# State-space layer with a mixture of experts: halved y products, a skip addition on GpSimd, x1 normalised a step later

### What is the reference?

```python
zxbcdt = u @ in_proj_w                      # z, xBC, dt
conv = sum(xp[:, i:i + L, :] * cw[i] for i in range(4)) + conv_bias
xBC = conv * sigmoid(conv)                  # x (8 heads x 64), B (128), C (128)
y, _ = _ssd(x * dt[..., None], A * dt, Bm, Cm, CHUNK)
y = y + D_param[None, None, :, None] * x    # the skip connection
y = y * (z * sigmoid(z))                    # the gate
y = y * rsqrt(mean(y * y) + EPS) * norm_weight
x1 = layernorm(u + y @ out_proj_w)
...
out = layernorm(x1 + p_max * expert(x1))    # best of 8 experts for each row
```

### What was edited?

The y product of each head is made as two matmuls of 64 stationary columns, each with its own 64 output rows. VectorE's taps wait for the one earlier tap of their own tile, no longer for the last tap of the whole group. The addition of the skip connection goes from VectorE to GpSimd. VectorE's gate product stands behind the state addition and the copy of the logits. The normalisation of x1 stood at the end of step t for chunk t-4; it stands in the next step now, for chunk t-5, behind the second group of taps. TensorE's and ScalarE's orders are as before.

```diff
@@ -443,6 +443,10 @@
 
                     wait(pool, q_s, c - 1)
                     pool.tensor_tensor(sdec[p], state[p], heads(cd_all, c), ALU.mult).then_inc(q_sd, 1)
+
+                    wait(pool, q_yv, 4 * c + 2)
+                    wait(pool, q_xd, c + 1)
+                    pool.tensor_tensor(y[p], y[p], xD[p], ALU.add).then_inc(q_yv, 1)
                 c, p = t - 3, 1 - par
                 if on(c):
 
@@ -645,7 +649,9 @@
                     wait(pe, q_xdt, c + 1)
                     edge(pe, q_yv, c, 4 * (c - 1) + 2)
                     for h in range(NH):
-                        pe.matmul(bank[5][:, h * HD:(h + 1) * HD], em[p][:, h, :], xdt[p][:, h, :], start=True, stop=True)
+                        for lo in range(0, P, HD):
+                            pe.matmul(bank[5][lo:lo + HD, h * HD:(h + 1) * HD], em[p][:, h, lo:lo + HD], xdt[p][:, h, :],
+                                      start=True, stop=True)
                     wait(pe, q_s, c - 1)
                     pe.matmul(bank[6][:, :], xs[p][:, XD_TILES + 1, :], state[p].rearrange("p h d -> p (h d)"),
                               start=True, stop=True).then_inc(q_y, 1)
@@ -996,9 +1002,9 @@
 
                     wait(dve, q_tap, 2 * c + n + 1)
                     for k in range(HALO):
-                        if k:
-                            wait(dve, q_conv, CONV * c + CONV // 2 * n + BANK_TILES * k)
                         for m in range(BANK_TILES * n, BANK_TILES * (n + 1)):
+                            if k:
+                                wait(dve, q_conv, CONV * c + CONV // 2 * n + BANK_TILES * (k - 1) + m % BANK_TILES + 1)
                             dve.scalar_tensor_tensor(out=cv[p][:, m, :], in0=conv_in(m, k, P),
                                                      scalar=cw_sb[:, m, k:k + 1], in1=cv[p][:, m, :], op0=ALU.mult,
                                                      op1=ALU.add).then_inc(q_conv, 1)
@@ -1019,6 +1025,12 @@
                                           cbm[p].unsqueeze(1).broadcast_to([P, 4, P]), ALU.mult).then_inc(q_m, 1)
                 if on(t):
                     taps(t, par, 1)
+                r, p = t - 5, 1 - par
+                if on(r):
+
+                    wait(dve, q_rstd, 2 * r + 2)
+                    dve.tensor_scalar(u_res[p], u_res[p], mv[p][:, 0:1], rstd[:, p:p + 1], ALU.subtract,
+                                      ALU.mult).then_inc(q_x1, 1)
                 c, p = t - 1, 1 - par
                 if on(c):
 
@@ -1050,21 +1062,12 @@
 
                     wait(dve, q_r, 3 * r + 1)
                     dve.bn_stats(bst[p], u_res[p]).then_inc(q_r, 1)
-                if on(c):
-                    wait(dve, q_yv, 4 * c + 2)
-                    wait(dve, q_xd, c + 1)
-                    dve.tensor_tensor(y[p], y[p], xD[p], ALU.add).then_inc(q_yv, 1)
                 if on(r):
                     wait(dve, q_r, 3 * r + 2)
                     wait(dve, q_rstd, 2 * (r - 1))
                     settled(dve, s_dve_turns)
                     dve.bn_aggr(mv[p], bst[p]).then_inc(q_r, 1)
                 if on(c):
-                    wait(dve, q_yv, 4 * c + 3)
-                    wait(dve, q_silz, c + 1)
-                    dve.tensor_tensor(y[p].rearrange("p h d -> p (h d)"), y[p].rearrange("p h d -> p (h d)"), zs[p],
-                                      ALU.mult).then_inc(q_yv, 1)
-
                     wait(dve, q_st, c + 1)
                     wait(dve, q_sd, c + 1)
                     dve.tensor_tensor(state[p], bank[4][:, :].rearrange("p (h d) -> p h d", h=NH), sdec[p],
@@ -1073,11 +1076,11 @@
                     wait(dve, q_lg, t - 5)
                     dve.tensor_copy(logits[:, bass.ds(t - 6, 1), :].rearrange("p o e -> p (o e)"), bank[3][:, D:D + NE]
                                     ).then_inc(q_lge, 1)
-                if on(r):
-
-                    wait(dve, q_rstd, 2 * r + 2)
-                    dve.tensor_scalar(u_res[p], u_res[p], mv[p][:, 0:1], rstd[:, p:p + 1], ALU.subtract,
-                                      ALU.mult).then_inc(q_x1, 1)
+                if on(c):
+                    wait(dve, q_yv, 4 * c + 3)
+                    wait(dve, q_silz, c + 1)
+                    dve.tensor_tensor(y[p].rearrange("p h d -> p (h d)"), y[p].rearrange("p h d -> p (h d)"), zs[p],
+                                      ALU.mult).then_inc(q_yv, 1)
 
             mamba_steps(dve, step, 0)
 
```

### What did one profiled run look like?

How to read it: one execution, slowest core, us unless ns; L and a number is a source line. 1 busy time by engine, 2 the same in 40 slices (tenths; PEclk the granted TensorE clock), 3 DMA queues, 4 the chain that set the end, 5 groups by cost and what they waited for, 6 DMA issues and landing times.

```text
span 827.6 us, 15998 instructions
## 1 busy us (share of the span) xinstructions
PE 755.3 (91%) x4712; PEld 627.6 (76%) x4712; DVE 538.3 (65%) x1418; ACT 443.9 (54%) x1065; POOL 416.8 (50%) x471
## 2 busy tenths in 40 slices
PE   6967999999999999999999843699999999999993
PEld 3555778777787877778777632599999999999993
DVE  0367999988989898898989739434444444444441
ACT  3447887877778777787777420133333333333330
POOL 0016667667576665756667413434444444444332
PEclk9979999999999999999999965599999999999997
DMA  5545610101101010000100072101101111111100
GB/s 145 180 157 185 212 34 26 40 20 38 32 25 37 20 38 27 30 32 25 38 25 20 26 280 102 39 26 39 32 31 36 40 38 39 39 34 27 39 8 1
DMA packets 35107, 46.83 MB, mean 57 GB/s; under 512 B 5133, under 2 KB 30225, under 8 KB 34930
## 3 DMA queue, kind: packets, MB, share of 16 engines
q1 hardware_dynamic: 20818, 20.12, 8.0%
q10 hardware_dynamic: 10496, 16.78, 5.8%
q0 software_dynamic: 3744, 9.31, 3.8%
HBM read 37.80 MB, written 9.31 MB: 57 GB/s over the span
## 4 chain that ended last, share of the span: by engine, by line
PE 52%; DVE 6%; issue 3%; ACTq 1%; POOL 1%; DMA 0%; DVEq 0%; ACT 0%; POOLq 0%
PE bank L755 17%; PE bank L767 16%; PE bank L626 3%; PE bank L648 3%; PE bank L595 2%; PE bank L650 2%; PE bank L686 2%; DVE arena L1002 1%; PE bank L744 1%; PE bank L636 1%; PE bank L709 1%; PE bank L665 1%; ACTq L851 1%; PE bank L577 1%; PE bank L700 1%
## 5 line engine op out<-in xcount | busy, mean ns | idle before, releaser
L1002 DVE SCALAR_TENSOR_TENSOR arena<-bank,arena 128x128 f32<-128x128 f32 x576 | 166.2, 345 | 12.3 <-ACT arena L814 6.5
L755 PE MATMUL bank<-arena 128*128 128x128 f32 x1248 | 148.0, 277 | 0.3 <-issue 0.3
L439 POOL TENSOR_TENSOR one_pass<-arena 128x1024 fp32r<-128x1024 f32 x64 | 120.1, 1898 | 50.4 <-DVE arena L989 50.4
L755 PEld LDWEIGHTS bank<-arena 128*128 128x128 f32 x1248 | 144.7, 194 | 0.7 <-issue 0.6
L767 PE MATMUL bank<-arena 128*128 x624 | 141.0, 379 | 0.0
L937 ACT ACTIVATE arena<-bank,arena 128x128 f32<-128x128 f32 x312 | 89.2, 369 | 84.8 <-PE bank L755 84.8
L767 PEld LDWEIGHTS bank<-arena 128*128 128x128 f32 x624 | 115.6, 190 | 14.1
L595 PEld LDWEIGHTS bank<-arena 128*128 128x128 f32 x768 | 93.8, 194 | 19.9 <-issue 13.9
L595 PE MATMUL bank<-arena 128*128 128x131 f32 x768 | 94.9, 280 | 4.9 <-DVE arena L1002 2.9
L1206 DVE TENSOR_TENSOR arena<-bank,arena 128x256 f32<-128x256 f32 x39 | 16.6, 425 | 117.2 <-PE bank L767 117.2
L429 POOL TENSOR_TENSOR arena<-arena 128x512 f32<-128x512 f32 x32 | 33.5, 1047 | 99.7 <-ACT arena L878 99.7
(11 more groups left out here) (168 smaller groups left out, 1287.4 us busy)
## 6 DMA issues: line engine op xcount, KB each, us to landing
arena<-in_L_ffn_W ACTq DMA_DIRECT2D x16, 1024.0 KB, 7.6
arena<-in_L_attn_u SPq DMA_DIRECT2D x64, 128.0 KB, 2.1
arena<-in_L_attn_u SPq DMA_DIRECT2D x16, 256.0 KB, 2.8
x_rows<-arena SPq DMA_DIRECT2D x32, 128.0 KB, 1.7
arena<-in_L_attn_in_proj_w SPq DMA_DIRECT2D x1, 1280.0 KB, 6.7
arena<-in_L_ffn_b SPq DMA_DIRECT2D x1, 1024.0 KB, 10.0
arena<-x_rows,arena POOLq DMA_INDIRECT x39, 3.4
out<-arena POOLq DMA_INDIRECT x39, 2.5
```

Source lines behind the costliest of these rows:

```text
L439: pool.tensor_tensor(ub[part], heads(values, c, P), masks[:, M_LE, :].unsqueeze(1) .broadcast_to([P, NH, P]), ALU.mult).then_inc(q_ub, 1)
L755: mm = pe.matmul(bank[(1, 6)[p] + m // 4][:, (m % 4) * P:(m % 4 + 1) * P], w1_cur[p][:, k, m * P:(m + 1) * P], xgT[p][:, k, :], start=(k = ...
L1002: dve.scalar_tensor_tensor(out=cv[p][:, m, :], in0=conv_in(m, k, P), scalar=cw_sb[:, m, k:k + 1], in1=cv[p][:, m, :], op0=ALU.mult, op1=AL ...
```

### How fast was the old version?

| | before |
|---|---|
| time, median of 3 | 829.1 us |
| profiled execution: its time / its span | 829.43 / 827.6 us |
| TensorE busy, 70 to 470 us | 393.64 of 400 us, granted clock 1.00 |
| VectorE busy, 70 to 470 us | 353.64 us |
| ScalarE busy, 70 to 470 us | 302.68 us |
| GpSimd busy, 70 to 470 us | 263.66 us |
| TensorE busy, 545 to 828 us (experts) | 269.43 of 283 us, granted clock 0.98 |

### Faster or slower?

New time over old: 1.144, so slower.

The changed kernel took 949.2 us (median of 4 runs, 947.99 to 950.07) beside 829.5 us before: a ratio of 1.144 with a 95% interval of 1.142 to 1.146, 120 us slower. The profiled execution took 947.99 us, with a span of 946.2 us.

A forecast was written before the change was run, and what follows sets the result against it. TensorE sets the pace at about 13 us a step. Added per step: 4.2 - 0.4 - 0.2 - 0.4 = 3.2 us, 27 times, 86 us; plus 27 us for the clock: 829.1 + 86 + 27 = 942 us, range 905 to 985.

The forecast's parts named there:

- The wait: TensorE at the transposes of x1, steps 5 to 31: stands still about 4 us (4.2 in the sum) until x1 is normalised.
- earlier and quicker taps: VectorE's tap groups: first taps start at most about 0.4 us earlier, finer waits may save 0.2 us over both groups.
- The serial chain: TensorE's work from x1's transposes to the end of the y products, 5.2 us, comes serially behind VectorE, which needs it.
- The clock: TensorE after each wait: part of the 5.2 us may run at granted clock 0.50; estimated 1 us a step, 27 us.
- The half y products: TensorE's y products: same weight columns in twice as many instructions, 1.6 us for 1.98, between no gain and half.
- The case on the other side: VectorE far enough ahead that x1's wait is free, y halves overlap fully, saving 0.9 us in 32 chunks: 800 us; faster 0.03.

### Why was the prediction right?

The prediction was 942 us with a range of 905 to 985; 949.2 us were measured, for 829.5 before. The main cause is the one it named: TensorE, whose order the change leaves alone, transposes x1 ahead of the output and y products, and the normalisation now comes behind both tap groups of that same step. With the normalisation moved from behind the second to behind the first taps, and all else as in the change, the kernel took 801.6 us: the place of one 0.4 us instruction is worth 148 us. With nothing changed in the kernel before but the normalisation, moved from its old place to behind the second taps, it took 1031.2 us.

**The wait.** It was counted at 4.2 us a step less 0.6 us for earlier and quicker taps, so 3.6 us. TensorE stood still 3.6 us a step for the normalisation. The time from the end of the state's share of y to the next transposes of x1 went from 7.8 us (311.07 to 318.88) to 11.2 us (313.37 to 324.55), 3.4 us more. The term was right, though one part of it was too small: each tap group went from 2.67 to 2.42 us, so that both gained 0.5 us and not the 0.2 us counted.

**The serial chain.** The argument was that TensorE's work behind the wait, up to the end of the y products, comes one after the other with VectorE's. It holds: VectorE idles 5.8 us a step for the y products, where it idled 1.0 us, and a step takes 17.5 us instead of 13.0 us. 27 steps of 4.5 us are about 122 us, for 120 measured.

**The clock.** It was expected to fall behind each wait, at an estimated 1 us a step without a working for that size, and cost 1.6 us: with work for nothing placed in the wait, so that TensorE stayed busy, the kernel took 904.8 us at a clock of 0.99, 44.5 us less than the change. The direction was right and the term too small by 0.6 us a step, about 17 us in all.

**The half y products.** They were put at a gain of 0.4 us a step, a guess between no gain and half. From the first y product to the start of the next product it was 1.81 us before and 1.08 us after, 0.73 us less. Alone they brought the kernel to 811.7 us, 0.977 of the time before. This term was also too small, by 0.3 us a step. The clock was a cost and this is a gain, so the two misses partly cancel, and the closeness of 942 to 949.2 us is in part luck. As measured, 3.4 us for the wait and 1.6 us for the clock, less 0.7 us for the halves, make 4.3 of the 4.5 us a step; the rest is not assigned. The Trainium skill, TensorE: Matmul & The Clock Gate, "Part 3: Packing small matmuls — row/col tiling", says that the array can be addressed in tiles, that the place of the output in PSUM decides the column tile, and that products in different tiles run at the same time. The trace agrees in the time: 32 half products took 1.15 us, 16 whole ones 1.98 us. Whether it is the products or their weight loads that overlap, these rows do not tell apart.

**What it did not see.** The case on the other side, that x1 comes in time and the kernel gains, was thought to have no slack, and in this order there was none; but the rest of the change is a gain of 3.5%, which 801.6 us shows. About 19 us of these 28 us came with the half y products alone; the finer tap waits, the gate's place and the addition on GpSimd were not timed one by one. Nor did TensorE set the pace quite alone: before the change its transposes of u started 0.14 us after VectorE's first taps ended. And the move of x1 has a reason: with GpSimd making the skip addition, the factor for the normalisation comes later, and with the normalisation at its old place VectorE waited 1.7 us a step for it and the kernel took 839.9 us, 1.2% slower than before. In this order it pays to move it, but it was moved one tap group too far.

### What carries over to other kernels?

When an instruction moves on one engine, look up in the other engines' fixed orders where its result is taken, and compare the two times in one profiled step; a consumer that stands early in its own program can turn two overlapping engines into two that take turns for part of the step. A wait on TensorE then costs its own length and, where the granted clock falls, more on what follows: here the output products took 3.44 us instead of 1.90. Work for nothing in the wait shows how much of the loss is clock. A loss of 14% can hide a gain of 3.5% in the same change, so the parts are to be timed apart.

### What did the runs show of the hardware?

The normalisation, a `tensor_scalar` of 128x256, took 0.41 us where GpSimd was idle and 1.83 us where it started inside a GpSimd product of 1.9 us, ending 0.15 us after it; in the full change it happened to start 0.3 us before such a product ended and took 0.46 us. That goes a long way to explain why, with the normalisation's move as the only change, 1031.2 us were measured where at most 995 had been expected.

After a standstill of 3.6 us a step the granted clock was 0.50 for 3.4 us in most steps, beginning in the step shown 0.5 us after TensorE had resumed. In every sixth step it was 0.50 for 6.8 us, beginning 0.9 us before TensorE resumed where it was read, and that step took 18.6 to 18.7 us, for 17.0 to 17.6 us of the others. In the kernel with only the normalisation moved, where TensorE stood still 5.4 us, the clock fell inside the standstill: 0.50 from 320 us on, with TensorE resuming at 321.98.
